# A routed expert layer in two parts: seven and nine tiles in place of eight and eight

## The diff under test

The first part has seven tiles (120 blocks) and the second nine (136 blocks). 120 blocks are seven and a half rounds, so the ring passes from one part to the other in the middle of the eighth round: the loop of SyncE runs HALVED - 1 rounds, then two rounds written out, in which the wait for the second part's scatters stands ahead of the load of the quad (four blocks) number 30, and a loop over the other rounds. Tile 7, the last of sequence 1, now belongs to the second part: GpSimd gathers it, when all blocks are stored, and sums it ahead of tile 8. VectorE holds tile 6 alone, and takes the statistics of sequence 1 in group 0 of attention instead of ahead of the second group's maxima; GpSimd's inverse deviation of sequence 1 follows on that, ahead of the gather of tile 8.

```diff
@@ -42,13 +42,16 @@
     KI = 96
 
 
-    TILES = (NT // 2, NT // 2)
+    TILES = (NT // 2 - 1, NT // 2 + 1)
     FIRST = (0, TILES[0])
     BODY = 16
-    BLOCKS = [-(-(n * P * TOP_K + E * (P - 1)) // (P * BODY)) * BODY for n in TILES]
-    BODIES = [n // BODY for n in BLOCKS]
+    EVEN = BODY // 2
+    BLOCKS = [-(-(n * P * TOP_K + E * (P - 1)) // (P * EVEN)) * EVEN for n in TILES]
     NB = sum(BLOCKS)
-    MINGLED = NT - BODIES[0] - 2
+    NBODY = NB // BODY
+    HALVED = BLOCKS[0] // BODY
+    assert BLOCKS[0] % BODY == EVEN and NB % BODY == 0 and HALVED + 1 <= NT // 2
+    MINGLED = TILES[0] - 1
     NPAIR = NB // 2
     COLS = [-(-n // P) for n in BLOCKS]
     HT = NT // 2
...
@@ -65,13 +68,13 @@
              (4, 0): ("x", 2), (4, 1): ("q", 2), (4, 2): ("k", 2), (5, 0): ("v", 2),
              (8, 0): ("x", 3), (8, 1): ("q", 3), (8, 2): ("k", 3), (9, 0): ("v", 3)}
     SLOTS = ((1, 2), (2, 2), (3, 0))
-    STATS_IN = {4: 2, 8: 3}
+    STATS_IN = {0: 1, 4: 2, 8: 3}
     TURN_IN = {i: b for (i, _), (what, b) in LATER.items() if what == "x"}
     PARTS_IN = {(0, 3): (1, 0), (1, 0): (1, 1), (4, 3): (2, 0), (5, 0): (2, 1)}
     HEAD_GROUPS = 10
     LOADS = {0: (2,), 1: (3,), 2: (4, 5), 3: (6,), 4: (7,), 6: (8, 9), 7: (10,), 8: (11,), 10: (12, 13), 11: (14,), 12: (15,)}
 
-    HELD = (6, 7)
+    HELD = (MINGLED,)
     EARLY = NPAIR - 16
     WITH_PAIRS = {EARLY + 4: ("x", 0), EARLY + 6: ("q", 0), EARLY + 8: ("k", 0)}
     NP = 3
...
@@ -329,29 +332,41 @@
             xq, oq = ([a.rearrange("(q j p) m -> p q j m", j=4, p=P) for a in d] for d in (xd, od))
             QUADS = [n // 4 for n in BLOCKS]
 
-            def quads(q, done, src, dst, store):
-
+            def load_quad(src, n, r):
+                sp.dma_start(xin[:, r], src[:, bass.ds(n, 1)].rearrange("p a j m -> p (a j) m")).then_inc(ld[r], 16)
+
+            def store_quad(dst, n, r, done):
+                sp.wait_ge(acc_done, done * 2 + (2 * r + 4))
+                sp.dma_start(dst[:, bass.ds(n, 1)].rearrange("p a j m -> p (a j) m"), ob[:, r]).then_inc(stq[r], 16)
+
+            for r in range(4):
+                load_quad(xq[0], r, r)
+            with sp.Fori(0, HALVED - 1) as j:
+                q = sp.snap(j * 4)
                 for r in range(4):
-                    if src is not None:
-                        sp.wait_ge(xt_ready, done * 2 + (2 * r + 2))
-                        sp.dma_start(xin[:, r], src[:, bass.ds(q + r, 1)].rearrange("p a j m -> p (a j) m")).then_inc(ld[r], 16)
-                    sp.wait_ge(acc_done, done * 2 + (2 * r + 4))
-                    sp.dma_start(dst[:, bass.ds(store + r, 1)].rearrange("p a j m -> p (a j) m"), ob[:, r]).then_inc(stq[r], 16)
-
-            for r in range(4):
-                sp.dma_start(xin[:, r], xq[0][:, r]).then_inc(ld[r], 16)
-            with sp.Fori(0, BODIES[0] - 1) as j:
+                    sp.wait_ge(xt_ready, q * 2 + (2 * r + 2))
+                    load_quad(xq[0], q + (4 + r), r)
+                    store_quad(oq[0], q + r, r, q)
+            for q in (4 * HALVED - 4, 4 * HALVED):
+                for r in range(4):
+                    n = q + 4 + r
+                    if n == QUADS[0]:
+                        for k in range(FLYING):
+                            sp.wait_ge(s_sc[1][k], 16 * (TILES[1] * TOP_K // FLYING))
+                    sp.wait_ge(xt_ready, q * 2 + (2 * r + 2))
+                    load_quad(xq[int(n >= QUADS[0])], n % QUADS[0], r)
+                    n -= 4
+                    store_quad(oq[int(n >= QUADS[0])], n % QUADS[0], r, q)
+            with sp.Fori(HALVED + 1, NBODY - 1) as j:
                 q = sp.snap(j * 4)
-                quads(q + 4, q, xq[0], oq[0], q)
-            for r in range(FLYING):
-                sp.wait_ge(s_sc[1][r], 16 * (TILES[1] * TOP_K // FLYING))
-            quads(0, QUADS[0] - 4, xq[1], oq[0], QUADS[0] - 4)
-            with sp.Fori(0, BODIES[1] - 1) as j:
-                q = sp.snap(j * 4)
-                quads(q + 4, q + QUADS[0], xq[1], oq[1], q)
+                for r in range(4):
+                    sp.wait_ge(xt_ready, q * 2 + (2 * r + 2))
+                    load_quad(xq[1], q + (4 + r - QUADS[0]), r)
+                    store_quad(oq[1], q + (r - QUADS[0]), r, q)
+
             write_parts(sp, 0)
             for r in range(4):
-                sp.wait_ge(acc_done, (QUADS[0] + QUADS[1] - 4) * 2 + (2 * r + 4))
+                sp.wait_ge(acc_done, (sum(QUADS) - 4) * 2 + (2 * r + 4))
                 sp.dma_start(oq[1][:, QUADS[1] - 4 + r], ob[:, r]).then_inc(stq[r], 16)
                 if r == 0:
                     sp.wait_ge(d_ready, NT + NPAIR - BODY // 2)
...
@@ -477,7 +492,7 @@
                 pool.sem_inc(summed, 1)
 
             for r in range(4):
-                pool.wait_ge(stq[r], 16 * BODIES[0])
+                pool.wait_ge(stq[r], 16 * (HALVED + (1 if 4 * HALVED + r < BLOCKS[0] // 4 else 0)))
             for t in range(TILES[0]):
                 if t >= 4:
                     pool.wait_ge(comb, TOP_K * (t - 3))
...
@@ -487,16 +502,17 @@
                 if t == TB:
                     rstd_of(2 * B)
             for r in range(4):
-                pool.wait_ge(stq[r], 16 * sum(BODIES))
+                pool.wait_ge(stq[r], 16 * NBODY)
             pool.wait_ge(s_wk, 4 * NT)
             pool.wait_ge(s_sh, NT)
-            for t in range(FIRST[1], NT):
+            bring(1, FIRST[1], back_slot(FIRST[1]))
+            sum_rows(FIRST[1])
+            rstd_of(2 * B + 1)
+            for t in range(2 * TB, NT):
                 bring(1, t, back_slot(t))
-                if t == FIRST[1]:
-                    rstd_of(2 * B + 1)
-                    continue
-                sum_rows(t - 1)
-                if t - 1 == 3 * TB - 1:
+                if t > 2 * TB:
+                    sum_rows(t - 1)
+                if t == 3 * TB:
                     rstd_of(2 * B + 2)
             sum_rows(NT - 1)
 
...
@@ -651,7 +667,7 @@
 
             act.wait_ge(s_vs, 1)
             act.wait_ge(s_vvs, 1)
-            act.wait_ge(comb, TOP_K * (TILES[0] - 2))
+            act.wait_ge(comb, TOP_K * (TB + 2))
             stage_values(0, 0)
             exps(0, 0)
             for i in range(HEAD_GROUPS):
...
@@ -954,13 +970,13 @@
                 v.tensor_tensor(parts[:, o, 2], qr[:, o], parts[:, o, 1], ALU.subtract).then_inc(s_part, 1)
 
             with v.Fori(0, MINGLED - 2) as t:
-                s0 = v.snap(t * 8 + (8 * BODIES[0] + 16))
+                s0 = v.snap(t * 8 + (8 * (NT // 2) + 16))
                 v.wait_ge(rows_back, t + 1)
-                dve_body(t + (BODIES[0] + 2), s0, t)
+                dve_body(t + (NT // 2 + 2), s0, t)
 
 
             for s in range(EARLY, NPAIR):
-                t = s // 8 - BODIES[0] - 2
+                t = s // 8 - NT // 2 - 2
                 if s % 8 == 0:
                     v.wait_ge(rows_back, t + 1)
                 dve_pair(s, s % 8)
...
@@ -1079,11 +1095,10 @@
             v.wait_ge(s_wa, 16 * 9)
             v_in(0, 6)
             for r in range(4):
-                v.wait_ge(stq[r], 16 * sum(BODIES))
+                v.wait_ge(stq[r], 16 * NBODY)
             v.wait_ge(s_wk, 4 * NT)
             for k in range(TOP_K):
                 combine(HELD, k)
-            stats(tmp, 1)
             for h in range(HG):
                 for a in range(2):
                     row_max(1, 1, h, a)
```

More of the change, by code:

```diff
@@ L584, in _ @@
                     act_pair(s0 + u, u)
-            with act.Fori(0, sum(BODIES) - 4) as j:
+            with act.Fori(0, NBODY - 4) as j:
                 s0 = act.snap(j * 8 + 16)
@@ L941, in add_row @@
                                        op0=ALU.mult, op1=ALU.add).then_inc(comb, 1)
-            assert sum(BODIES) == NT
+            assert NBODY == NT
             for t in range(2):
                 dve_body(t, 8 * t)
-            with v.Fori(0, BODIES[0]) as j:
+            with v.Fori(0, NT // 2) as j:
                 dve_body(j + 2, v.snap(j * 8 + 16))
```

## What the kernel has to compute

```python
x = _layernorm(x + _L0_attn_ref(x, ...))          # recurrence
# expert layer: E = 64, TOP_K = 8, I = 88
rw = _route(x, gate_w, gate_bias)                 # 8 weights for each token
expert_out = vmap(lambda g, u, d: _mlp(x, g, u, d))(Wg, Wu, Wd)
routed = einsum('eth,te->th', expert_out, rw)
shared = _mlp(x, Sg, Su, Sd)                      # _mlp: silu(x @ gw.T) * (x @ uw.T) @ dw.T
x = _layernorm(x + routed + shared)
x = _layernorm(x + _L1_attn_ref(x, ...))          # 16 heads, softmax over 512 positions
x = _layernorm(x + _L1_ffn_ref(x, ...))           # 128 -> 512 -> 512 -> 128
```

## Where the time went without the edit

| what | before |
|---|---|
| median of the runs | 756.92 us |
| the profiled execution's own time | 760.6 us |
| span of the profile | 758.6 us |
| TensorE busy | 582.9 us (77%) |
| VectorE busy | 495.8 us (65%) |
| ScalarE busy | 383.3 us (51%) |
| GpSimd busy | 343.9 us (45%) |
| mean granted TensorE clock | 0.875 |
| load of four blocks, from issue to landing | 3.3 us |
| store of four blocks, from issue to landing | 2.5 us |
| chain that ended last, by engine | PE 51%, DVE 15%, DMA 11%, issue 10%, POOL 9%, ACT 4% |

### Its profile

One profiled execution on the slowest core, in us unless ns is written; L12 is line 12 of the kernel. 1 busy time (PEld: TensorE's weight loads), 2 busy tenths in 40 slices (PEclk: granted clock), 3 DMA queues, 4 the chain that ended last, 5 costly groups with the idle time before them and its releaser, 6 DMA issues.

```text
span 758.6 us, 12454 instructions
## 1 busy us (share of the span) xinstructions
PE 582.9 (77%) x3470; PEld 345.4 (46%) x3471; DVE 495.8 (65%) x1138; ACT 383.3 (51%) x858; POOL 343.9 (45%) x374
## 2 busy tenths in 40 slices
PE   4922940019999999999867978878989998788885
PEld 2422620019898989898721222222322332434443
DVE  4597881006565656777778678677977782486665
ACT  4200410005666666566512636566766777466773
POOL 6021577775656525654457886277554000100001
PEclk9965875559999999999965888899999999988998
DMA  6999731135777767776752242115204100000000
GB/s 197 382 362 250 295 103 48 52 118 157 212 202 209 200 181 199 205 204 179 205 122 64 67 126 81 45 32 168 56 2 131 53 1 1 1 1 1 14 15 29
DMA packets 102273, 94.22 MB, mean 124 GB/s; under 512 B 11421, under 2 KB 87293, under 8 KB 102013
## 3 DMA queue, kind: packets, MB, share of 16 engines
q1 hardware_dynamic: 94042, 76.96, 33.9%
q0 software_dynamic: 8192, 16.79, 7.8%
HBM read 46.02 MB, written 47.24 MB: 123 GB/s over the span
## 4 chain that ended last, share of the span: by engine, by line
PE 51%; DVE 15%; DMA 11%; issue 10%; POOL 9%; ACT 4%; SPq 1%; POOLq 0%; DVEq 0%; ACTq 0%
PE ps L1267 9%; PE ps L1283 7%; PE ps L1379 6%; POOL xd L447 6%; PE ps L1389 6%; PE ps L1520 5%; PE ps L1369 5%; DVE mx L1005 4%; DMA xd<-xt,idx 4%; PE ps L1262 4%; PE ps L1275 3%; DMA big<-od,idx 2%; POOL big L462 2%; DMA scr<-places 2%; DVE st L717 2%
## 5 line engine op out<-in xcount | busy, mean ns | idle before, releaser
L1005 DVE TENSOR_REDUCE mx<-ps 128x2 f32<-128x1024 f32 x128 | 151.2, 1217 | 52.1 <-PE ps L1369 51.4
L625 ACT ACTIVATE big<-ps 128x512 f32<-128x512 f32 x256 | 140.9, 596 | 76.1 <-PE ps L1379 73.9
L447 POOL DMA_INDIRECT xd<-xt,idx x128 | 127.6, 997 | 86.1 <-issue 58.9
L404 POOL TENSOR_SCALAR rstd<-mv 128x4 f32<-128x4 f32 x20 | 4.6, 230 | 226.2 <-DVE mv L720 226.2
L568 ACT ACTIVATE sg<-ps 128x176 f32<-128x176 f32 x128 | 40.6, 317 | 129.3 <-PE ps L1267 129.3
L462 POOL DMA_INDIRECT big<-od,idx x80 | 76.8, 959 | 60.8 <-issue 24.5
L919 DVE COPY xbT<-ps 128x256 f32<-128x256 f32 x128 | 53.8, 420 | 75.8 <-PE ps L1262 73.5
L1262 PE MATMUL ps<-idf,big 128*128 128x128 f32 x256 | 50.8, 280 | 65.8 <-DMA big<-xd 60.9
L1267 PE MATMUL ps<-arena,xbT 128*128 x512 | 99.7, 318 | 1.3 <-DVE xbT L919 1.1
L1379 PE MATMUL ps<-arena 75*128 75x512 bf16 (+1 forms) x256 | 89.9, 407 | 11.1 <-ACT big L625 5.9
L1369 PE MATMUL ps<-arena 72*128 72x512 bf16 (+1 forms) x256 | 77.9, 420 | 20.4 <-DVE mx L1005 18.9
(11 more groups left out here) (206 smaller groups left out, 862.6 us busy)
## 6 DMA issues: line engine op xcount, KB each, us to landing
xd<-zeros SPq DMA_DIRECT2D x2, 8192.0 KB, 44.4
big<-xd SPq DMA_DIRECT2D x64, 256.0 KB, 3.3
od<-big SPq DMA_DIRECT2D x64, 256.0 KB, 2.5
arena<-scr SPq DMA_DIRECT2D x96, 96.0 KB
arena<-w_gu SPq DMA_DIRECT2D x1, 5632.0 KB
scr<-places SPq DMA_DIRECT2D x8, 384.0 KB, 3.2
arena<-w_d SPq DMA_DIRECT2D x1, 2816.0 KB
xd<-xt,idx POOLq DMA_INDIRECT x128, 2.2
```

What stands on the lines that cost most here:

```text
L447: pool.indirect_dma_start(out=xd[f], out_offset=bass.IndirectOffsetOnAxis(ap=idx[:, t, k:k + 1], axis=0), in_=xt[:, t], in_offset=None).th ...
L625: act.activation(ering[:, HG * (mt % 2) + h], ps[:, 4 + h % 2, :], ACT.Exp, scale=SCALE).then_inc(exp_ready, 1)
L1005: v.tensor_reduce(mx[:, k, TB * h + 2 * a:TB * h + 2 * a + 2], ps[:, 2 * a:2 * a + 2, :], AX_X, ALU.max).then_inc(s1_free, 1)
```

## On the chip

Change in run time: +2.2%.

| what | before | after |
|---|---|---|
| median of the runs | 756.62 us | 771.86 us |
| the profiled execution's own time | 760.6 us | 775.57 us |
| span of the profile | 758.6 us | 773.8 us |
| TensorE busy | 582.9 us | 593.4 us |
| VectorE busy | 495.8 us | 495.7 us |

The ratio is 1.0222 with a 95% interval from 1.0177 to 1.0266: the changed kernel is 2.2% slower. VectorE's work is the same to 0.1 us. TensorE has the same work too, but is busy with it for 10.5 us more: what the change costs is waiting, and time at TensorE's lower clock.

The account below looks back on a forecast made before the run. The prediction took TensorE to pace the block phase at 12.8 us a round, with GpSimd's scatters beside it. Its terms, 6.4 + 1 - 2 + 5 = about 10 us, gave 767 us, from 757 to 775 in 8 cases of 10.

Parts of the forecast that it names:

- The start: Start of the block phase: 8 scatters, 10 us, fewer, so blocks begin at about 157 us instead of 167.
- The stall: Between the two parts: second part lands at 266, its first block starts at 269, TensorE stalls some 16 us.
- The half round and the restart: Blocks of the second part: half a round more costs 6.4 us, a slower restart of TensorE about 1 us.
- The seam to attention: From blocks to attention: VectorE adds one held tile instead of two, about 2 us back; attention starts 5 us late.
- The second wait: In attention: GpSimd waits for sequence 1's statistics before tile 8; sequence 2 about 7 us late, 5 counted.
- The sum: Whole kernel: 6.4 + 1 - 2 + 5 = about 10 us slower, 767 us.
- The rival: Second part's scatters at first part's pace land near 245, blocks end 10 us earlier, about 748 us; over 1% faster: 0.06.

## Looking back

### Why the prediction was right in its direction and too small in its size

**The main cause.** The changed kernel is 2.2% slower mainly because TensorE runs out of blocks in the middle of the eighth round. GpSimd's scatters of the second part set that moment: nine tiles of 12.5 us, begun at 153.7 us, land at 266.3, and the first part, one tile shorter, is computed by 254.5. TensorE is idle for 14.74 us. With GpSimd no longer waiting for each tile of the second part to land, so that its scatters end at 245 us, and nothing else altered, the changed kernel took 755.99 us instead of 771.86 (ratio to the kernel before 0.9978 instead of 1.0222). The same edit in the kernel with two equal parts gave a ratio of 0.994 (0.9876 to 1.0003). The rest of the loss is a second wait, at the seam to attention, told below.

**The start.** The prediction had the blocks begin 10 us earlier, near 157 us; the first block's transposes stand at 157.6 against 167.1 before, 9.5 us earlier. Right.

**The stall.** It had the second part land at 266 and its first block start at 269, after some 16 us without work. Measured: 266.3, 269.2 and 14.7 us. Right. Each tile of the second part pays for its own landing: 12.5 us against 10.1 for eight scatters in a row at 1.26 us. GpSimd waits 2.06 to 3.31 us between two tiles, and the last scatter of a tile, 64 KB, takes 2.23 to 3.48 us from issue to landing. The Trainium skill, page "DMA: Bandwidth & Descriptors", section "Anatomy of one DMA — SWDGE (gpsimd) path", gives such a DMA a fixed part of about 2.0 us and a small one for the bytes, 2.15 us in all as an estimate for 64 KB; the shortest landings of this trace agree within 0.1 us, and the longest are 1.3 us above it.

**The half round and the restart.** It charged 6.4 us for half a round more behind the stall and 1 us for a slower restart. The first pair of blocks behind the stall was 6.2 us late, so the half round was right. Three pairs on the blocks were 9.0 us late, so the restart took 2.8 us: for 6 us from 269.2 the granted clock was 0.52 (1.2 GHz), and four products of 0.76 us took 1.38. Attention, with VectorE's first row maxima, began 9.4 us late. This term was about a third of what it should have been, although the start of the block phase in the kernel before shows the same thing, a mean clock of 0.63 over its first 8 us after an idle time. The Trainium skill, page "TensorE: Matmul & The Clock Gate", section "Part 1: The HAM clock gate", says that the array comes out of idleness at half rate; here too the trace agrees.

**The seam to attention.** It expected 2 us back because VectorE adds up one tile instead of two between its first and its second group of row maxima in attention; the lateness fell from 9.4 to 6.2 us between these, 3.2 us back. Right in kind.

**The second wait.** It forecast that GpSimd, waiting for sequence 1's statistics before it gathers tile 8, would make sequence 2 late by 7 us, and gave 5 of these to the end. The mechanism was right and the term too small. With this half of the change alone, in the kernel with two equal parts, the time rose by 1.14% (0.63 to 1.65%), about 8.6 us: GpSimd idle for 10.14 us, VectorE then for 8.16 us, and a stage behind that of 68.4 us instead of 63.9. With the gather of tile 8 moved ahead of the wait as well, the ratio was back at 1.0006. In the changed kernel's own profile this wait does not appear. In that execution VectorE itself came late to sequence 2's statistics, 12.4 us after the kernel before, and the sum of tile 11 ended 0.2 us ahead of its use. TensorE had a clock of 0.50 from 480 to 490 us there, which is worth some 5 us as an estimate (10 us of work at half speed), and two short VectorE instructions lost 1.6 us beside GpSimd; the rest is not explained. The timed runs have to decide: moving the gather ahead took the changed kernel from 1.0222 to 1.0136, with intervals that touch.

**The sum.** Predicted about 10 us and 767 us; measured 15.2 us by the medians and 16.8 us by the ratio. The terms that were off are the restart, 2 us too small, and the second wait, which cost 0.9 to 1.3% or 6.5 to 9.7 us in three pairs of runs, and so was 1.5 to 5 us too small; the tile that VectorE no longer adds up gave back 1 us more than forecast. By the ratios, the earlier start is worth 1.5% (with neither the stall nor the second wait the changed kernel took 744.77 us, 0.985 of the kernel before), the second wait takes 1.3% back (0.9978 with it alone left in), and the stall with its restart another 2.4% (1.0222 with both).

**The rival.** The prediction named as the other outcome that the second part's scatters might run at the first part's pace, with 748 us. When they were made to do so, they took the stall away and attention began 9 us earlier than before, but the time came to 756.0 and not 748, because the second wait was still there; without it as well the time was 744.8.

What stays open: why the clock of TensorE differs between executions in attention's first groups, and so how much of the second wait an execution of the changed kernel pays; and what lengthens the stage behind that wait.

### What to carry to other kernels

When work is moved from one part of a two-part pipeline to the other, compare two clocks at the seam: when the consumer runs out of the first part, and when the producer has finished the second. Here the producer had some 3 us in hand; moving one tile of sixteen took the consumer some 15 us ahead and the producer 3 us behind, and all that the earlier start had won was lost there. Before a wait is put into an engine's queue that works in order, move ahead of it whatever doesn't depend on it: in the kernel with two equal parts one gather issued ahead of such a wait was worth 1.1%.

### What the runs showed of the hardware

A wait can cost TensorE more than its length, because the clock follows. After 14.7 us without work it ran at a granted clock of 0.52 for 6 us and lost 3 us. After 8.8 us without work in attention, while VectorE waited for GpSimd's sum, the clock stood at 0.50 for the next 6.4 us of the stage. That stage took 68.4 us, against 63.9 us in the kernel before. Most of the difference was idle time of TensorE, and its mean clock does not explain it: 0.88 with 68.4 us, but 0.89 with 63.6 us in the changed kernel with the gather moved ahead. So in that kernel the lower clock cost this stage nothing that shows.

A profile of one execution can also hide a wait. In the changed kernel's a stretch at the lower clock stood just ahead of it and the waiting engine came late, so that the wait of 8.2 us, seen in two kernels with the same order of work, went unseen. Another part of a delay can stand in long instructions: VectorE's instructions of 0.12 and 0.17 us took 1.20 and 0.68 us while GpSimd worked on its sum. No run here tests what holds them up.
